# A three-layer graph network in fp32: turns in fp32r, other homes for rows, a rebuilt set-up and 96-row windows

### What is the reference?

```python
h = jnp.maximum(_layernorm(x, axis=-1), 0.0)
# layer widths: 128 -> 256 -> 256 -> 128
def _mean_agg(x, src, dst, n):
    msg_sum = jax.ops.segment_sum(x[src], dst, num_segments=n)
    cnt = jax.ops.segment_sum(jnp.ones((src.shape[0], 1), x.dtype), dst, num_segments=n)
    return msg_sum / jnp.maximum(cnt, 1.0)
def _sage_conv(x, src, dst, Wl, bl, Wr):
    return _mean_agg(x, src, dst, x.shape[0]) @ Wl.T + bl + x @ Wr.T
h = _sage_conv(h, src, dst, Wl0, bl0, Wr0)
h = jax.nn.relu(_batch_norm(h, gamma0, beta0))
h = _sage_conv(h, src, dst, Wl1, bl1, Wr1)
h = jax.nn.relu(_batch_norm(h, gamma1, beta1))
h = _sage_conv(h, src, dst, Wl2, bl2, Wr2)
return x + jax.nn.log_softmax(h, axis=-1)
```

### What does the change do?

- Second and third layer: the turns of edge and node rows read their rows and an identity matrix as fp32r instead of fp32. The first layer's stay fp32.
- The windows of message rows have 96 rows instead of 128 (load, selection, products), unless a block has more than 96 edges, which now sets the flag.
- The first layer's node rows, the raw weights and the third layer's `x` and logits change their buffers; the first layer's gathered edge rows lie in a part of `hT` that this layer doesn't use.
- The set-up loads the destinations shifted by one from the input both ways instead of from a stored copy, splits the loads over two queues, finds the coarse starts ahead of the run ends, brings the starts to one partition by PE instead of over DRAM, and has the flag after 6 steps instead of 10. The first three pairs of gathers are issued ahead of the flag. The high and low parts of the second layer's weights are made between the first two layers.
- The gathers of the second and third layer stand four slots earlier in the pipeline.

```diff
+    SPAN = 96
+        ident_r = sb("ident_r", [P, P], F32R)
-        w_raw = sb("w_raw", [P, 6, 2, HID])
+        z_sb = sb("z_sb", [P, U, 2 * HID])
+        w_raw = z_sb[:, :, :].rearrange("p m (c k) -> p m c k", c=2)
+        x_sb = sb("x_sb", [P, 6, 2, HID])
...
-        x_in = w_raw[:, :, 1, :]
+        x_in = x_sb[:, :, 1, :]
...
-        x_rows = rows_in[:, :, :].rearrange("p u (h f) -> p (u h) f", h=2)
+        x_rows = x_sb[:, :, :, :].rearrange("p u h f -> p (u h) f")
+        edge_x = hT_of["e"][:, :, 1, :, :].rearrange("p u j f -> p u (j f)")
...
+                if kind == "e" and l == 0:
+                    r.rows_in = edge_x
...
         def runs_apart(eng):
+            eng.wait_ge(s_more, FLAG_READY)
+            return eng.value_load(apart_flag[0:1, 0:1], min_val=0, max_val=TILES + BLOCKS)
+
+        def more_of(eng, i):
             eng.wait_ge(s_more, MORE_READY)
...
+        def window_rows(with_more):
+            return P if with_more else SPAN
...
-            sp.wait_ge(s_meta, META_SORTED)
-            sp.dma_start(dst_rows_dram[0:PAIRS, :], dst_f[0:PAIRS, :]).then_inc(s_dstf, 16)
-            sp.wait_ge(s_const, 6)
-            sp.dma_start(dst_rows_dram[PAIRS:PAIRS + 1, :], scratch[0:1, :]).then_inc(s_dstf, 16)
-            sp.wait_ge(s_dstf, 32)
-            flat = dst_rows_dram.rearrange("r c -> (r c)")
-            sp.dma_start(dst_prev[1:PAIRS, :], flat[ROW - 1:EPAD - 1].rearrange("(r c) -> r c", c=ROW)).then_inc(s_shift, 16)
...
-            sp.dma_start(dst_next[0:PAIRS, :], flat[1:EPAD + 1].rearrange("(r c) -> r c", c=ROW)).then_inc(s_shift, 16)
...
-            sp.wait_ge(s_meta, META_START)
-            sp.dma_start(start_dram, start_i[0:PAIRS, :]).then_inc(s_start, 16)
-            sp.wait_ge(s_start, 16)
-            sp.dma_start(start_line[0:1, :], start_dram.rearrange("r g -> (r g)").rearrange("(a n) -> a n", a=1)).then_inc(s_start, 16)
-            sp.wait_ge(s_start, 32)
...
-                        sp.dma_start(win[:, u, 0:W + 1], y_dram[l][bass.ds(start, P), :]).then_inc(n.win[u], 16)
+                        sp.dma_start(win[0:span, u, 0:W + 1], y_dram[l][bass.ds(start, span), :]).then_inc(n.win[u], 16)
...
             pool.wait_ge(s_meta, META_COLS)
+            for i in range(R):
+                for a in range(2):
+                    pool.indirect_dma_start(out=edge[0].rows_in[:, i, a * CIN:(a + 1) * CIN], out_offset=None, in_=x,
+                                            in_offset=bass.IndirectOffsetOnAxis(ap=src_col[:, 2 * i + a:2 * i + a + 1], axis=0),
+                                            bounds_check=N - 1, oob_is_err=False).then_inc(edge[0].loaded[i], 16)
             apart = runs_apart(pool)
...
-                passes(pool, apart, [(0, STORE[l] + (21 if l == 0 else 11), gather)], pool_stages)
+                passes(pool, apart, [(0, STORE[l] + (21, 15, 15)[l], gather)], pool_stages)
...
+            pe.wait_ge(s_meta, META_START)
+            for g in range(GROUPS):
+                mm = pe.transpose(ps_m[1][0:1, 0:PAIRS * GROUPS].rearrange("p (r g) -> p g r", g=GROUPS)[:, g, :],
+                                  start_c[0:PAIRS, g:g + 1], ident[0:PAIRS, 0:PAIRS])
...
-                                mm = pe.transpose(ps[:, (2 * c + j) * P:(2 * c + j) * P + q], a, ident[0:q, 0:q])
+                                at = ps[:, (2 * c + j) * P:(2 * c + j) * P + q]
+                                if l == 0:
+                                    mm = pe.transpose(at, a, ident[0:q, 0:q])
+                                else:
+                                    mm = pe.transpose(at.bitcast(F32R), a.bitcast(F32R), ident_r[0:q, 0:q])
...
-                                    pe.matmul(ps[0:q, j * W:(j + 1) * W], sel_r[:, v, j, 0:q], part[:, v, 0:W],
+                                    pe.matmul(ps[0:q, j * W:(j + 1) * W], sel_r[0:k, v, j, 0:q], part[0:k, v, 0:W],
...
-                                pe.matmul(ps[0:q, j * W:(j + 1) * W], sel[:, v, j, 0:q], win[:, u, 0:W],
+                                pe.matmul(ps[0:q, j * W:(j + 1) * W], sel[0:k, v, j, 0:q], win[0:k, u, 0:W],
...
+            act.wait_ge(s_const, 4)
+            act.dma_start(next_i[0:PAIRS - 1, :], dst[1:(PAIRS - 1) * ROW + 1].rearrange("(r c) -> r c", c=ROW)).then_inc(s_edges, 16)
...
+            more_step(dve.scalar_tensor_tensor(out=wide[:, :], in0=more_f[:, :], scalar=float(SPAN), in1=late[:, :],
+                                               op0=ALU.is_gt, op1=ALU.max, accum_out=any_f[:, :]), 5)
+            more_step(dve.tensor_copy(apart_flag[:, :], any_f[:, :]), 6)
...
-            dve.wait_ge(s_wc, 2 * sum(CH))
-            dve.tensor_copy(w_hi[:, :, :, :], wT[:, 2:4, :, :]).then_inc(s_w_parts, 1)
-            dve.wait_ge(s_w_parts, 1)
-            dve.tensor_tensor(w_lo[:, :, :, :], wT[:, 2:4, :, :], w_hi[:, :, :, :].bitcast(F32), ALU.subtract).then_inc(s_w_parts, 1)
...
                         dve.memset(acc_sq[:, :], 0.0).then_inc(s_bn, 1)
+                        dve.tensor_copy(w_hi[:, :, :, :], wT[:, 2:4, :, :]).then_inc(s_w_parts, 1)
+                        dve.wait_ge(s_w_parts, 1)
+                        dve.tensor_tensor(w_lo[:, :, :, :], wT[:, 2:4, :, :], w_hi[:, :, :, :].bitcast(F32), ALU.subtract).then_inc(s_w_parts, 1)
+                        dve.tensor_copy(ident_r[:, :], ident[:, :]).then_inc(s_w_parts, 1)
```

More of the change, by code:

```diff
@@ L57, in gnn_kernel @@
     sorted_dram = nc.dram_tensor("sorted", [EPAD, 2], F32, kind="Internal").ap()
-    start_dram = nc.dram_tensor("starts", [PAIRS, GROUPS], I32, kind="Internal").ap()
     with ExitStack() as ctx:
@@ L95, in gnn_kernel @@
         next_i = sb("next_i", [P, ROW], I32)
+        prev_i = sb("prev_i", [P, ROW], I32)
         next_f = sb("next_f", [P, ROW])
@@ L127, in gnn_kernel @@
         scratch = sb("scratch", [P, ROW])
-        start_i = sb("start_i", [P, GROUPS], I32)
+        start_c = sb("start_c", [P, GROUPS])
         start_line = sb("start_line", [1, PAIRS * GROUPS], I32)
@@ L135, in gnn_kernel @@
         late = sb("late", [1, BLOCKS])
-        before_f = sb("before_f", [1, BLOCKS])
+        wide = sb("wide", [1, BLOCKS])
         before_i = sb("before_i", [1, BLOCKS], I32)
@@ L186, in gnn_kernel @@
         acc_sq = sb("acc_sq", [P, 512])
-        t_sb = w_raw[:, :, 0, :].rearrange("p u (j f) -> p u j f", j=2)
+        t_sb = x_sb[:, :, 0, :].rearrange("p u (j f) -> p u j f", j=2)
         neg_max = sb("neg_max", [P, U, 2])
@@ L207, in gnn_kernel @@
         s_found = sem("s_found")
-        s_start = sem("s_start")
+        s_src = sem("s_src")
+        s_coarse = sem("s_coarse")
+        s_sorted = sem("s_sorted")
         s_ypad = sem("s_ypad")
@@ L332, in gnn_kernel @@
         BN_STEPS = 11
[L334 to L342, removed]
+        META_DST = 1
+        META_UNSORTED = 2
+        META_DIAG = 3
+        META_ENDS = 12
+        META_LINE = 16
+        META_INV = 25
+        META_COLS = 26
+        META_START = 27
+        FLAG_READY = 6
+        MORE_READY = 11
         WINDOW = [6, 5, 11]
@@ L352, in runs_apart @@
         def runs_apart(eng):
-            eng.wait_ge(s_more, MORE_READY)
+            eng.wait_ge(s_more, FLAG_READY)
             return eng.value_load(apart_flag[0:1, 0:1], min_val=0, max_val=TILES + BLOCKS)
         def more_of(eng, i):
+            eng.wait_ge(s_more, MORE_READY)
             n = eng.value_load(more_i[0:1, bass.ds(i, 1)], min_val=0, max_val=TILES)
@@ L494, in _ @@
         def _(sp):
[L496 to L501, removed]
+            sp.wait_ge(s_const, 4)
+            sp.dma_start(dst_i[0:PAIRS - 1, :], dst[0:(PAIRS - 1) * ROW].rearrange("(r c) -> r c", c=ROW)).then_inc(s_edges, 16)
+            sp.dma_start(dst_i[PAIRS - 1:PAIRS, 0:LAST_ROW], dst[(PAIRS - 1) * ROW:E].rearrange("(r c) -> r c", r=1)).then_inc(s_edges, 16)
+            sp.dma_start(prev_i[1:PAIRS - 1, :], dst[ROW - 1:(PAIRS - 1) * ROW - 1].rearrange("(r c) -> r c", c=ROW)).then_inc(s_edges, 16)
+            sp.dma_start(prev_i[PAIRS - 1:PAIRS, 0:LAST_ROW + 1], dst[(PAIRS - 1) * ROW - 1:E].rearrange("(r c) -> r c", r=1)).then_inc(s_edges, 16)
+            sp.dma_start(prev_i[0:1, 1:ROW], dst[0:ROW - 1].rearrange("(r c) -> r c", r=1)).then_inc(s_edges, 16)
+            sp.wait_ge(s_const, 6)
+            sp.dma_start(dst_rows_dram[PAIRS:PAIRS + 1, :], scratch[0:1, :]).then_inc(s_dstf, 16)
+            sp.wait_ge(s_meta, META_DST)
+            sp.dma_start(dst_rows_dram[0:PAIRS, :], dst_f[0:PAIRS, :]).then_inc(s_dstf, 16)
             for m, w in enumerate(W_ALL):
@@ L519, in _ @@
                 sp.dma_start(sorted_rows[0:PAIRS, :, :], sorted_dram.rearrange("(r c) v -> r c v", c=ROW)).then_inc(q_back, 16)
[L521 to L529 removed]
+                sp.wait_ge(s_sorted, 1)
+                sp.dma_start(dst_rows_dram[0:PAIRS, :], dst_f[0:PAIRS, :]).then_inc(s_dstf, 16)
+                sp.wait_ge(s_dstf, 48)
+                flat = dst_rows_dram.rearrange("r c -> (r c)")
```

(90 more changed lines are left out.)

24 lines of the change are left out of this document (6 added, 18 removed).

### What did one profiled run look like?

How to read it: one execution, slowest core, us unless ns; L and a number is a source line. 1 busy time by engine, 2 the same in 40 slices (tenths; PEclk the granted TensorE clock), 3 DMA queues, 4 the chain that set the end, 5 groups by cost and what they waited for, 6 DMA issues and landing times.

```text
span 3019.0 us, 99220 instructions
## 1 busy us (share of the span) xinstructions
PE 2870.4 (95%) x21392; PEld 2699.8 (89%) x21393; DVE 2737.6 (91%) x9282; ACT 2723.7 (90%) x8134; POOL 1103.4 (37%) x1057
## 2 busy tenths in 40 slices
PE   1899999999999799999999999999899999999999
PEld 0688888888888799999999999999799999999998
DVE  3899999999998699999999999999588888878788
ACT  1799999999999699999999999998699999999999
POOL 2322222222220444444444444430444444444441
PEclk8899999999999899999999999999899999999999
DMA  1798888888887799999999999997899999999998
GB/s 41 228 276 274 273 273 274 272 275 272 275 272 251 214 279 277 282 278 276 283 277 281 279 276 283 277 279 245 239 313 305 307 309 301 309 304 308 300 309 280
DMA packets 613208, 824.67 MB, mean 273 GB/s; under 512 B 56870, under 2 KB 384804, under 8 KB 613092
## 3 DMA queue, kind: packets, MB, share of 16 engines
q1 hardware_dynamic: 572164, 707.54, 75.6%
q0 software_dynamic: 40928, 115.88, 13.1%
HBM read 502.24 MB, written 320.96 MB: 273 GB/s over the span
## 4 chain that ended last, share of the span: by engine, by line
PE 79%; DMA 10%; issue 4%; DVE 3%; ACT 2%; POOL 1%; POOLq 0%; SPq 0%; DVEq 0%; ACTq 0%
PE ps_z L806 18%; PE ps_z L815 17%; PE ps_z L787 14%; PE ps_t L768 8%; DMA edge_rows<-z,idx_ring 7%; PE ps_z L783 6%; PE ps_m L806 5%; PE ps_m L815 4%; PE ps_m L768 3%; PE ps_t L759 3%; POOL edge_rows L662 1%; DMA edge_rows<-z,src_col 1%; DVE z_sb L1268 1%; ACT z_sq L944 1%; ACT n_hT L914 1%
## 5 line engine op out<-in xcount | busy, mean ns | idle before, releaser
L914 ACT ACTIVATE n_hT<-ps_t,shift_c,scale_c 128x256 f32<-128x256 f32 x1564 | 835.4, 566 | 98.8 <-PE ps_t L768 97.8
L815 PE MATMUL ps_z<-wT,n_hT 128*128 128x128 f32 (+1 forms) x4692 | 816.5, 310 | 0.2 <-ACT n_hT L914 0.2
L815 PEld LDWEIGHTS ps_z<-wT,n_hT 128*128 128x128 f32 x4692 | 677.6, 191 | 42.8 <-ACT n_hT L914 0.6
L787 PE MATMUL ps_z<-win,sel 128*128 128x256 f32 (+1 forms) x3128 | 645.0, 328 | 0.0
L662 POOL DMA_INDIRECT edge_rows<-z,idx_ring x330 | 510.0, 1545 | 206.6 <-POOL idx_ring L657 143.5
L1237 DVE TENSOR_TENSOR acc_sq<-acc_sq,z_sq 128x512 f32<-128x512 f32 (+1 forms) x782 | 531.8, 680 | 10.6 <-ACT z_sq L937 9.6
L935 ACT ACTIVATE z_sb<-ps_z 128x512 f32<-128x512 f32 (+1 forms) x782 | 472.7, 604 | 61.2 <-PE ps_z L806 28.3
L787 PEld LDWEIGHTS ps_z<-win,sel 128*128 128x128 f32 x3128 | 472.2, 191 | 24.0
L768 PE MATMUL ps_t<-ident,rows_in 128*128 128x128 f32 x3128 | 470.7, 273 | 6.2 <-DMA rows_in<-z 6.2
L657 POOL COPY idx_ring<-src_col 128x2 int32 x246 | 168.0, 683 | 840.2 <-DVE e_h_rows L1157 438.4
L937 ACT ACTIVATE z_sq<-ps_z 128x512 f32<-128x512 f32 (+1 forms) x782 | 473.4, 605 | 0.0
(11 more groups left out here) (175 smaller groups left out, 6158.9 us busy)
## 6 DMA issues: line engine op xcount, KB each, us to landing
z<-z_sb SPq DMA_DIRECT2D x390, 512.0 KB
rows_in<-z SPq DMA_DIRECT2D x390, 512.0 KB
win<-y SPq DMA_DIRECT2D x782, 128.5 KB
y<-y_sb SPq DMA_DIRECT2D x196, 257.0 KB
rows_in<-in_x SPq DMA_DIRECT2D x195, 256.0 KB, 3.6
w_raw<-in_x POOLq DMA_DIRECT2D x195, 256.0 KB
out_dram<-z_sb SPq DMA_DIRECT2D x195, 256.0 KB
win<-y SPq DMA_DIRECT2D x391, 64.5 KB
```

Of the source, the lines that this page charges most:

```text
L787: pe.matmul(ps[0:q, j * W:(j + 1) * W], sel[:, v, j, 0:q], win[:, u, 0:W], start=(j == 0), stop=False, skip_group_check=True)
L815: mm = pe.matmul(ps[0:q, j * W:(j + 1) * W], hT, wT[:, 2 * l + (kind == "n"), c, 0:W], start=(kind == "e" and j == 0 and c == 0), stop=(j ...
L914: ins = act.activation(r.hT_sb[:, v, c, :, 0:q], a, ACT.Relu, bias=shift_c[:, l - 1, c:c + 1], scale=scale_c[:, l - 1, c:c + 1], accum_out ...
```

### How long did it take before?

| | |
|---|---|
| time, median of 3 | 3028.83 us (3023.05 to 3029.77) |
| the profiled execution | 3020.66 us, span 3019.0 us, granted clock 0.985 |
| PE, PEld, DVE, ACT busy | 95%, 89%, 91%, 90% of the span |
| POOL busy | 37% |
| HBM read, written | 502.24 MB, 320.96 MB |
| chain that ended last | PE 79%, DMA 10%, issue 4%, DVE 3%, ACT 2% |

### Faster or slower?

New time over old: 0.9955, so close to no change.

The changed kernel takes 3014.17 us (median of 18 runs, 3005.89 to 3026.54) against 3028.78 us before (18 runs); the ratio is 0.9955, 95% interval 0.9943 to 0.9967. The forecast was 2984 us. The profiled execution has a span of 3012.2 us against 3019.0 us.

What follows compares the result with a forecast made beforehand. The prediction took PE, with VectorE close behind, to bound the second layer and transfers the third. Sum: 3029 - 8 - 23 - 14 = 2984 us, 8 in 10 between 2958 and 3008; faster 0.90.

Steps and rivals of the forecast that it cites:

- the second layer's term: Second layer: VectorE, its work unchanged, has almost no idle time to give; 0.08 us in four blocks, 8 us over 98 edge rows.
- The size of an fp32r turn: Second and third layer: 128 fp32r columns take about half of an fp32 turn, of which four take 0.44 us.
- the 1.1 us that the sum gave to PE: Second layer: five groups of cheaper turns in the four-block period give PE 1.1 us.
- fewer bytes against a transfer limit: Third layer: transfers hold the rate; 16.5 KB less of 689 KB a block, 2.4%, saves 21 us; 23 us counted in all.
- The set-up: Start: the 5.96 us reload and 2.30 us return of the starts go, first message rows are fetched earlier; 14 us gained.
- node statistics and the first window: Set-up: the edge path starts nearly 20 us sooner, but these come behind it, so 14 us is counted.
- strongest way to a slower kernel: Two layers: fp32r turns at twice 0.44 us cost PE 2.2 us more per four blocks, some 350 us; about 3350 us; slower 0.05.

### Why was the prediction wrong?

**The main cause: in the second layer, freeing PE filled VectorE completely, and with VectorE's last gap gone GpSimd was stopped five times, at about 10 us of the layer each.** The kernel as changed takes 3014.17 us against 3028.78 us, 15 us less, where 45 us less were forecast. The profile of the changed kernel has five GpSimd instructions of 35 to 38 us in the second layer; each ends only where VectorE runs out of work, because the rows that GpSimd should gather are those that the other engines wait for. The second layer took 1135.9 us instead of 1095.5 us. With that layer's turns alone put back in fp32 the stops were gone, it took 1096.6 us, and the kernel's ratio to before fell from 0.9955 to 0.9868. The fp32r turns of that layer put alone into the kernel before, with the first layer's rows in the buffers that they need, made it slower, 3074.6 us against 3022.93 us. And with the fp32r turns kept but VectorE's sum of the message rows left out (0.60 us of work in four blocks; the batch norm then lacks their part of the mean), the stops were gone too, and the kernel took 2941.98 us: 59 us of VectorE's work less gave some 65 us by the ratios. So it is neither the type of the turns as such nor the place of the gathers (with them moved back there were six stops and 3017.32 us), but the idle time that VectorE has left.

What these runs show is the condition, and not what tips a single wait. With no gap left, the copies still ended within 2.9 us for some 140 us before each of the two first stops; every short copy that met a busy VectorE ended inside its selection instruction, and the first long copy let 13 of these pass. What does change on the way is that VectorE's sum of squares reads 0.76 to 0.80 us at the stops, with starts 0.60 us apart, against 0.67 to 0.70 us all through the layer in the kernels without stops. Why a stop begins there stays open.

**The step that failed** was the second layer's term: VectorE has almost no idle time to give, so 8 us are gained, and nothing is lost by taking it. The sum has no term for GpSimd, whose copies and gathers share the layer with VectorE. Its arithmetic held between stops: in the full stretches the copies on GpSimd, one for four blocks, stand about 11.15 us apart in the changed kernel (at 1115.48, 1126.64 and 1137.81 us, for example), against 11.28 us from one edge turn to the next before. That is 98 x 0.12 = 12 us. As an estimate, the layer without stops would have taken 1095.5 - 12 = 1083.7 us; it took 1135.9 us, so a stop costs 52.2 / 5 = 10.4 us. The kernel before with the fp32r turns alone gives 1142.8 us with six stops, 9.9 us each, and the run with the gathers moved back 1144.6 us with six, 10.2 us each. The mean copy by GpSimd in this layer was the sign in the profile before, 1247 ns:

```profile
L657 POOL COPY idx_ring<-src_col 128x2 int32 x79 | 98.5, 1247 | 375.5 <-PE ps_m L768 375.5
```

That is six times the 0.19 us that it needs when VectorE is idle. It shows that the copies wait for VectorE, though not yet that they can stop: with the second layer's turns put back it was 1208 ns.

The length of a stop has a plain reading. Three edge rows are gathered ahead, which is work for 3 x 11.16 = 33.5 us. As long as it lasts VectorE issues one instruction behind the other and GpSimd waits; when it is used up, PE stands still for 9 to 10 us, VectorE for 7 to 8 us, and GpSimd gets through. Two engines wait for each other in a ring, and only the drained pipeline breaks it.

The Trainium skill, page "SBUF — State Buffer", section "Who interferes with whom", says that VectorE and GpSimd share one pair of ports, that a VectorE instruction with two SBUF inputs, or a copy or cast in a two-port mode, locks out a GpSimd instruction that reads SBUF, and that the second to issue blocks until the first finishes. Most of the second layer's VectorE work is of these kinds (two casts, two subtractions and a sum of squares in each block; the selection is not a cast and has one large input in SBUF), and the trace agrees that the small copy is held back: 0.19 us with VectorE idle, 2.8 us with it busy, and it ends in the selection. In these traces a wait outlasts one instruction of 0.60 us by far: 38 us at worst. Which port is taken, and whether the casts run in a two-port mode, no run here shows.

**The size of an fp32r turn.** Half of the fp32 one was forecast, 0.22 us for four; they took 0.29 us instead of 0.44 us. The window products behind them grew from 0.48 to 0.55 us for four. With VectorE relieved, PE needs 10.90 us for four blocks against 11.28 us, 0.38 us less and not the 1.1 us that the sum gave to PE.

**The third layer.** 23 us were forecast, 29 us came (904.4 to 875.4 us), but the reason given, fewer bytes against a transfer limit, is wrong, and that the sizes lie near each other is luck. The next three runs all have the second layer's turns in fp32. With windows of 128 rows put back the kernel kept its time (0.9854 of before, against 0.9868 with 96 rows), while the transfers ran at 312 GB/s, above the 306 GB/s taken for their limit. With that layer's turns put back in fp32 it also kept its time (0.9865). With its gathers put back four slots the ratio rose to 0.9894, and PE waited 48.7 us for gathered rows in 750 us. The kernel before had that wait too, 33.4 us; the changed one does not. So the earlier gathers hold the largest share, 8 us by the ratios, whose intervals just overlap, and up to 19.5 us by the profiles; the rest of the 24 to 29 us is not settled between rows and turns, neither of which moved the timed runs by itself.

**The set-up.** 14 us were forecast, 20.6 us came: the first layer's last product moved from 983.9 to 963.3 us, as its first had from 100.78 to 79.30 us. The forecast took some 6 us off the gain for node statistics and the first window; none of it was lost by the first product. Of it 2.5 us went back between the first two layers; the weight parts and the identity that VectorE now makes there stand in that stretch's chain, though no run isolated them.

**Sum.** -20.6 + 2.5 + 40.4 - 29.0 = -6.7 us, and the profiled spans differ by 3012.2 - 3019.0 = -6.8 us. The medians differ by 15 us: the profiled execution of the kernel before (3020.66 us) lies 8 us below that kernel's median, that of the changed one (3014.0 us) at its median. Runs of the changed kernel spread over 21 us.

The forecast's strongest way to a slower kernel, an fp32r turn at twice the price, did not happen; nor does its 350 us follow from its own terms, as 2.2 us for 98 groups of four blocks in two layers are 431 us before any idle time of PE is taken off. The way in which the second layer did get slower is not among its rivals.

### What carries over to other kernels?

Before a busy engine is relieved, ask which engine then has no gap left, and who depends on that one's gaps: here the second layer ran without a stop while VectorE had 0.1 us idle in every 11 us, and with five or six once that was gone. A tiny GpSimd instruction whose mean time is several times its shortest is the sign to look for, and taking a little work off VectorE can then be worth more than the work itself. A DMA share of 0.99 shows that transfers are under way, not that they set the pace; look in the chain for whom the engines wait, and try the wait first.

### What did the runs show of the hardware?

- A GpSimd copy of 128x2 integers took 0.19 us with VectorE idle, 0.8 to 2.8 us with VectorE nearly or wholly busy, and up to 38 us; the issue of an indirect DMA took 1.0 us and up to 35 us.
- Every such copy of at most 2.8 us that met a busy VectorE in the second layer ended inside its `TENSOR_SCALAR` (the selection), in the kernel before (81 of 81) as in the changed one (63 of 63).
- A VectorE sum of two 128x512 tensors read 0.67 to 0.70 us in the kernels without stops and 0.67 to 0.80 us in the changed one, with the next instruction at the least 0.60 us behind it in all.
- In the stop itself the granted clock fell to 0.57 in a slice of 10 us in which PE was busy for 2.14 us, and was 0.92 in the next.
- Four fp32r turns of 128 columns took 0.29 us, four fp32 ones 0.44 us.
- The DMA share read 0.99 at 306 GB/s and 1.00 at 312 GB/s in the third layer.
